# Attention and mixture of experts on one core: in blocks 5 to 14 the maxima of a block are all found in its own max half

### What is the reference?

```python
xn = layernorm(x)                      # x: 32 sequences x 256 tokens x 128
q = (xn @ Wq + bq)                     # 16 heads of 8 channels
k = ((xn @ Wk + bk) @ Wl + bl)
v = ((xn @ Wv + bv) @ Wl + bl)
attn = softmax(q @ k.T * scale)        # per head and sequence, 256 x 256
a = (attn @ v) @ Wo + bo
# mixture: 8 experts, the best 2 of each token
h = gelu(xn @ w1[e] + b1[e])           # 128 -> 512
y = h @ w2[e] + b2[e]                  # 512 -> 128
m = layernorm(sum(gate[e] * y[e])) * ln_g + ln_b
out = x + a + m
```

### What does the change do?

Blocks 1 to 4 and block 15 keep their early max units. Blocks 5 to 14 have none: all 16 units are scored as eight pairs in the block's own max half, two pairs in step 0 and one in each of steps 1 to 6. `c_ps`, which is thereby free in the softmax halves of blocks 4 to 13, serves there as a third score buffer, and softmax units are scored two at a time. In blocks 5 to 14 the first side of the maxima is turned in step 3 and the second at unit 1 of the softmax half. Most mixes of expert outputs on VectorE move from max halves to softmax halves, and their normalization to step 2 of the next max half. The strips of the next block are loaded from step 3 on instead of step 1.

```diff
@@ -60,13 +60,16 @@
 STEPS = 7
 PAIR_AT = (0, 2, 3, 4, 5)
-RECIP_AT, STRIPS_AT = 3, 1
-LAST = NB - 1
+OWN_AT = (0, 0, 1, 2, 3, 4, 5, 6)
+RECIP_AT = 3
+LAST, HELPED = NB - 1, 4
 EARLY, EARLY_AT = (0, 2, 4, 1, 3, 5), (1, 3, 5, 8, 10, 12)
 AHEAD = (0, 1, 2, 3)
-V_AT, TURN_AT, Q_AT, K_AT, WO_AT = 0, 2, 6, 9, 12
+V_AT, SIDE_AT, TURN_AT, Q_AT, K_AT, WO_AT = 0, 1, 2, 6, 9, 12
 XG_AT, UP_AT, MT_AT = 14, 15, (6, 13)
@@ -78,11 +81,12 @@
-COMBINE = {("M", 6): (0,), ("M", 7): (1,), ("M", 8): (2,), ("M", 9): (3,), ("M", 11): (4, 5), ("M", 12): (6, 7),
-           ("M", 13): (8, 9), ("M", 14): (10, 11), ("S", 14): (12,), ("S", 15): (13, 14, 15)}
-MIX_STEPS = ((1, 2, 3), (3, 4, 5))
-MIX_AT = {("S", 14): ((4, 6, 8),), ("S", 15): ((0, 1, 2), (3, 4, 5), (6, 7, 8))}
-NORM_M = 14
+COMBINE = {("S", 5): (0,), ("S", 6): (1,), ("S", 7): (2,), ("S", 8): (3,), ("M", 11): (4,), ("S", 11): (5,), ("M", 12): (6,),
+           ("S", 12): (7, 8), ("M", 13): (9,), ("S", 13): (10,), ("M", 14): (11,), ("S", 14): (12,), ("S", 15): (13, 14, 15)}
+MIX_STEPS = ((1, 2, 3),)
+MIX_AT = {("S", 12): ((1, 4, 7), (8, 10, 13)), ("S", 14): ((4, 6, 8),), ("S", 15): ((0, 1, 2), (3, 4, 5), (6, 7, 8))}
+MIX_ALONE = ((4, 8, 13),)
+NORM_S, NORM_M = 2, 14
 ACT_NORM = 12
@@ -106,7 +110,23 @@
     return sum(b * T >= t for t, _ in GROUPS) - 1
-MT_STEPS = (2, 6)
+def has_early(b):
+    return 0 < b <= HELPED or b == LAST
+def three_buffers(b):
+    return not has_early(b + 1)
+def mT_steps(b):
+    return (2, 6) if has_early(b) else (3,)
+def strips_at(b):
+    return 1 if has_early(b + 1) else 3
 def unit(n):
@@ -117,6 +137,8 @@
     if b == 0 or b >= LAST:
         return {}
+    if not has_early(b):
+        return {at: tuple(n for i, a in enumerate(OWN_AT) if a == at for n in (2 * i, 2 * i + 1)) for at in OWN_AT}
     first = len(EARLY)
     assert first + 2 * len(PAIR_AT) == UNITS
     return {at: (first + 2 * i, first + 2 * i + 1) for i, at in enumerate(PAIR_AT)}
@@ -124,7 +146,7 @@
 def early_units(b):
-    if b >= NB:
+    if b >= NB or not has_early(b):
         return {}
     if b < LAST:
         return {at: (n,) for at, n in zip(EARLY_AT, EARLY)}
@@ -244,7 +266,7 @@
         a_ps, b_ps = ab_ps[:, 0, :], ab_ps[:, 1, :]
         def soft_banks(b, n):
-            if b < NB - 1:
+            if not three_buffers(b):
                 return s_ps[:, n % 2]
             return c_ps[:, :, :] if n % 3 == 2 else s_ps[:, n % 3]
@@ -421,14 +443,14 @@
                     load_num(b - 1)
                     return
                 for i in range(1, STEPS):
-                    for side in range(2):
-                        if i == MT_STEPS[side]:
+                    for side, at in enumerate(mT_steps(b)):
+                        if i == at:
                             store_m(b, side)
                     if i <= len(qs) - 1 or i == len(qs) == SHARE[LAST - 1]:
                         after_tile(qs[i - 1])
                     if i == 1:
                         load_num(b - 1)
-                    if i == MT_STEPS[0] + 1:
+                    if i == mT_steps(b)[0] + 1:
                         load_m(b, 0)
                     if i == RECIP_AT:
                         store_r(b - 1)
@@ -436,12 +458,16 @@
                             store_out(c)
                     if i == RECIP_AT + 1:
                         load_r(b - 1)
-                load_m(b, 1)
+                if has_early(b):
+                    load_m(b, 1)
             def soft_half(b):
                 qs = tiles_of(b)
                 if len(qs) and b != LAST - 1:
                     after_tile(qs[-1])
+                if b > 0 and not has_early(b):
+                    store_m(b, 1)
+                    load_m(b, 1)
                 if b >= LAST:
                     store_r(b - 1)
                     load_r(b - 1)
@@ -639,7 +665,6 @@
             work("M", LAST - 1)
             rstd2_of(12)
             gather(15)
-            finish_block(10)
             finish_block(11)
             rstd2_of(13)
             residual(NB - 2)
@@ -760,8 +785,8 @@
                         gelu(qs[i])
                         if 0 < i < len(qs) - 1:
                             take_xg(qs[i + 1])
-                    if 0 < b < LAST and STRIPS_AT <= i < STRIPS_AT + 4:
-                        load_qk(b + 1, i - STRIPS_AT)
+                    if 0 < b < LAST and strips_at(b) <= i < strips_at(b) + 4:
+                        load_qk(b + 1, i - strips_at(b))
             def soft_half(b):
                 if b == 0:
@@ -1144,10 +1169,9 @@
                             ln1_nmr(4 * batch + i - 1)
                         if 4 <= i < 7:
                             take_z(4 * batch + i - 4)
-                    if i == MT_STEPS[0]:
-                        take_mT(b, 0, b_ps)
-                    if i == MT_STEPS[1]:
-                        take_mT(b, 1, a_ps)
+                    for side, at in enumerate(mT_steps(b)):
+                        if i == at:
+                            take_mT(b, side, ab_ps[:, 1 - side, :])
                     for n in units.get(i, ()):
                         take_max(b, n, s_ps[:, n % 2])
                     if i == STEPS - 1:
@@ -1157,6 +1181,9 @@
                         recip(b - 1)
                     if 0 < i < len(qs) or i == len(qs) == SHARE[LAST - 1]:
                         take_y(qs[i - 1])
+                    if i == NORM_S:
+                        for c in COMBINE.get(("S", b - 1), ()):
+                            normalize(c)
                     if batch is not None:
                         if i < 4:
                             ln1_stats(4 * batch + i)
@@ -1189,6 +1216,8 @@
                 for n in range(UNITS):
                     if n == V_AT and b + 1 < NB:
                         take_v(b + 1)
+                    if n == SIDE_AT and b > 0 and not has_early(b):
+                        take_mT(b, 1, b_ps)
                     for m in early.get(n, ()):
                         take_max(b + 1, m, c_ps)
                     if n % 4 == 3 and b != ACT_O:
@@ -1214,7 +1243,7 @@
                     if b == NB - 1 and n in NMR2_AT:
                         nmr2_of(NMR2_AT[n])
                     for k, c in enumerate(cs):
-                        at = MIX_AT["S", b][k]
+                        at = MIX_AT.get(("S", b), MIX_ALONE)[k]
                         if n in at:
                             mix(c, at.index(n))
@@ -1390,10 +1419,15 @@
                     pe.wait_ge(m_loaded[0], b * 16 + 16)
                 if n == UNITS // 2:
                     pe.wait_ge(m_loaded[1], b * 16 + 16)
-                if b == NB - 1 and n >= 3:
+                if three_buffers(b) and n >= 3:
                     pe.wait_ge(exp_done, b * UNITS + n - 2)
-                elif b == NB - 1 and n == 2:
-                    pe.wait_ge(max_done, NB * UNITS)
+                elif three_buffers(b) and n == 2:
+                    if b == 0:
+                        pe.wait_ge(z_ready, 8)
+                    elif b < NB - 1:
+                        pe.wait_ge(gelu_done, FC * FIRST[b + 1])
+                    else:
+                        pe.wait_ge(max_done, NB * UNITS)
                 elif n >= 2:
                     pe.wait_ge(exp_done, b * UNITS + n - 1)
                 elif b < LAST:
@@ -1527,12 +1561,14 @@
                 for i in range(STEPS):
                     if 0 < i < k:
                         up(qs[i], None)
-                    if i == MT_STEPS[0]:
+                    if i == mT_steps(b)[0]:
                         b_free = make_mT(b, 0, b_ps, b_free)
-                    if i == MT_STEPS[1]:
+                    if i in mT_steps(b)[1:]:
                         a_free = make_mT(b, 1, a_ps, a_free)
                     for m in units.get(i, ()):
-                        if m < len(EARLY) + 2:
+                        if not has_early(b) and m < 2:
+                            pe.wait_ge(exp_done, (b - 1) * UNITS + UNITS - 2 * m)
+                        elif has_early(b) and m < len(EARLY) + 2:
                             pe.wait_ge(exp_done, (b - 1) * UNITS + UNITS - 1 + m % 2)
                         else:
                             pe.wait_ge(max_done, b * UNITS + m - 1)
@@ -1562,9 +1598,9 @@
                 if SHARE[b] and b != LAST - 1:
                     b_free = down(FIRST[b + 1] - 1, b_free)
                 for n in range(UNITS):
-                    if b < NB - 1 and n + 2 < UNITS:
+                    if not three_buffers(b) and n + 2 < UNITS:
                         soft_scores(b, n + 2)
-                    if b == NB - 1 and n % 2 == 0 and n + 2 < UNITS:
+                    if three_buffers(b) and n % 2 == 0 and n + 2 < UNITS:
                         soft_scores(b, n + 2)
                         soft_scores(b, n + 3)
                     for m in early.get(n, ()):
@@ -1579,9 +1615,14 @@
                     if n == XG_AT and first_tile is not None:
                         b_free = turn_first_xg(first_tile, b_free)
```

(7 more changed lines are left out.)

### What did one profiled run look like?

One profiled execution on the slowest core, in us unless ns is written; L12 is line 12 of the kernel. 1 busy time (PEld: TensorE's weight loads), 2 busy tenths in 40 slices (PEclk: granted clock), 3 DMA queues, 4 the chain that ended last, 5 costly groups with the idle time before them and its releaser, 6 DMA issues.

```text
span 941.0 us, 19766 instructions
## 1 busy us (share of the span) xinstructions
PE 809.3 (86%) x7149; PEld 583.5 (62%) x7149; DVE 624.5 (66%) x1238; ACT 493.5 (52%) x800; POOL 363.3 (39%) x368
## 2 busy tenths in 40 slices
PE   5678889888999899989989998998999999976874
PEld 4654675755857567675757666585775857554433
DVE  7875646866567655566656665664668877786683
ACT  4315557355665555636565564646556565632463
POOL 3274110056476002754505010103627072426754
PEclk9558999979999899999999999999999999995577
DMA  5779964846646457585655648375674857552122
GB/s 169 234 219 290 284 197 160 259 139 173 177 150 181 135 141 202 148 225 171 176 154 160 191 126 205 108 181 148 189 217 126 243 178 178 165 125 74 45 51 89
DMA packets 109822, 159.49 MB, mean 169 GB/s; under 512 B 20016, under 2 KB 60592, under 8 KB 109728
## 3 DMA queue, kind: packets, MB, share of 16 engines
q1 hardware_dynamic: 83120, 106.42, 39.3%
q10 hardware_dynamic: 18416, 35.02, 13.6%
q0 software_dynamic: 8192, 16.79, 6.3%
HBM read 94.87 MB, written 65.36 MB: 170 GB/s over the span
## 4 chain that ended last, share of the span: by engine, by line
PE 51%; DVE 18%; issue 13%; DMA 6%; POOL 5%; ACT 3%; SPq 2%; ACTq 1%; POOLq 0%; DVEq 0%
PE ab_ps L1465 14%; PE c_ps L1452 13%; PE ab_ps L1419 7%; DVE mx L1016 6%; POOL xs_dram L542 5%; PE s_ps L1406 3%; PE s_ps L1380 2%; PE ab_ps L1262 2%; DVE o_sb L1038 2%; DMA xs_dram<-prob 2%; PE ab_ps L1429 1%; PE ab_ps L1264 1%; PE ab_ps L1263 1%; PE ab_ps L1369 1%; PE c_ps L1380 1%
## 5 line engine op out<-in xcount | busy, mean ns | idle before, releaser
L728 ACT ACTIVATE prob<-s_ps 128x1024 f32<-128x1024 f32 x251 | 248.6, 1024 | 145.0 <-PE s_ps L1406 144.9
L1016 DVE TENSOR_REDUCE mx<-s_ps 128x4 f32<-128x1024 f32 x160 | 187.6, 1215 | 41.0 <-PE s_ps L1380 40.9
L721 ACT ACTIVATE h<-c_ps,w_buf 128x256 f32<-128x256 f32 x340 | 136.5, 471 | 148.5 <-PE c_ps L1452 148.3
L1452 PE MATMUL c_ps<-xgT,w_buf 128*128 128x256 f32 x680 | 168.7, 392 | 28.0 <-issue 15.8
L1465 PE MATMUL ab_ps<-w_all,h 128*128 x1360 | 176.3, 285 | 10.5 <-DVE mT L1024 5.6
L1465 PEld LDWEIGHTS ab_ps<-w_all,h 128*128 128x128 f32 x1360 | 164.6, 198 | 18.3 <-issue 16.4
L1452 PEld LDWEIGHTS c_ps<-xgT,w_buf 128*128 128x128 f32 x680 | 125.1, 194 | 50.6 <-issue 21.9
L1419 PE MATMUL ab_ps<-prob,V 128*16 128x256 f32 x2048 | 148.0, 410 | 8.1 <-ACT prob L728 3.9
L542 POOL DMA_INDIRECT xs_dram<-xn,dest x128 | 123.9, 968 | 53.7 <-issue 37.6
L558 POOL DMA_INDIRECT yg<-y_dram,dest x128 | 122.8, 959 | 42.6 <-issue 37.2
L570 POOL TENSOR_TENSOR num<-num,rden 128x512 f32<-128x512 f32 x15 | 19.1, 1271 | 292.4 <-DMA rden<-r_dram 292.4
(11 more groups left out here) (172 smaller groups left out, 864.9 us busy)
## 6 DMA issues: line engine op xcount, KB each, us to landing
w_buf<-wrec SPq DMA_DIRECT2D x85, 322.0 KB, 4.7
q_dram<-q_hl SPq DMA_DIRECT2D x48, 256.0 KB
k_dram<-k_hl SPq DMA_DIRECT2D x48, 256.0 KB, 2.7
Ks<-k_dram ACTq DMA_DIRECT2D x64, 192.0 KB
Qs<-q_dram ACTq DMA_DIRECT2D x60, 192.0 KB
xg<-xs_dram SPq DMA_DIRECT2D x85, 128.0 KB, 4.2
y_dram<-ysb SPq DMA_DIRECT2D x85, 128.0 KB
xs_dram<-yg ACTq DMA_DIRECT2D x10, 512.0 KB, 6.9
```

The lines of the kernel that those rows point to most:

```text
L721: nc.scalar.activation(h[:, q % 2, c, :], c_ps[:, c // 2, c % 2 * TS:(c % 2 + 1) * TS], ACT.Gelu, bias=w_buf[:, q % WB, B1 + c:B1 + c + 1] ...
L728: nc.scalar.activation(prob[:, n % PSLOTS], soft_banks(b, n), ACT.Exp, scale=SCALE).then_inc(exp_done, 1)
L1016: nc.vector.tensor_reduce(mx[:, 2 * s:2 * s + 2, 4 * g + j:4 * g + j + 2].rearrange("p u j -> p j u"), banks.rearrange("p j (u k) -> p j u ...
L1452: last = nc.tensor.matmul(c_ps[:, c // 2, c % 2 * TS:(c % 2 + 1) * TS], w_buf[:, q % WB, c * P:(c + 1) * P], xgT[:, q % 2, :], start=True, ...
```

### What were the times without the change?

| | us |
|---|---|
| median of three runs | 938.51 |
| lowest, highest | 935.77, 947.02 |
| the profiled execution's own time | 942.74 |
| its span | 941.0 |
| TensorE matmuls busy (86% of the span) | 809.3 |
| VectorE busy (66%) | 624.5 |
| ScalarE busy (52%) | 493.5 |
| GpSimd busy (39%) | 363.3 |
| share of TensorE, VectorE, DMA in the chain that ended last | 51%, 18%, 6% |

### What did the forecast say?

TensorE was taken to bound the middle blocks. Max halves add 43 us and softmax halves give back 30 us, a sum of +13 us: 951 us, slower by 1.3%, with a range of 926 to 972 us.

### Faster or slower?

Change in run time: +7.3%.

The changed kernel takes 1009.53 us in the median of four runs (1004.50 to 1028.83), against 937.15 us for the kernel before: a ratio of 1.073, with a 95% interval of 1.064 to 1.083. It is slower, and by more than five times what was forecast. The profiled execution is the longest of the four, 1028.83 us with a span of 1027.1 us, so its sums stand about 2% above the median.

The account below looks back on a forecast made before the run.

Parts of the forecast that it names:

- TensorE bounds both halves, and little is to be had from its idle time: Middle blocks: TensorE busy 23.27 of 24.90 us (max half), 24.61 of 26.90 us (softmax half); about 3.9 us idle per block.
- Step 0: the second pair waits for VectorE, 2.9 us a block: Max halves, step 0: second pair waits until VectorE has reduced the first; next tile's matmuls begin about 2.9 us later.
- The end of the half, and 43 us for all max halves: Second softmax score waits 2.36 us for last reductions; per block 3.8 us (seven tiles), 5.3 us (six); 43 us with block 14.
- Block 14: Its max half: six reductions more and one mix fewer, some 3 us added.
- The softmax halves give back 3 us each, 30 us: Ten softmax halves: six reductions and lone score products leave, scores in overlapping pairs; 3 us saved each, 30 us.
- the moved turn and load: Softmax halves: second side's transposition gives 0.6 us back; its serial turn, later load and the mixes keep much idle time.
- The strongest way to the other side, all idle time leaves the softmax halves: Three buffers also take all 2.3 us of idle from each softmax half: 52 us saved against 43, time near 929 us.
- The later strips have slack and cost nothing: Loading the next block's strips later has slack and costs nothing.

### Why was the prediction wrong?

The main cause of the slowdown: the change lines up hand-overs that were hidden before, so that TensorE, the bounding engine, waits at them for VectorE and for the maxima's way through DRAM, and runs part of its products at a lower clock. The max halves hold three pairs more with two buffers, the last reductions and the turned maxima stand right ahead of what needs them, and in the softmax halves new waits take back the work that left. In the profile of the changed kernel the max halves of blocks 5 to 14 take 337.2 us against 276.0, the softmax halves of blocks 4 to 13 289.3 us against 272.2. Of these 78 us, 47 are idle time of TensorE (100.4 us against 53.8), and 32 are nearly the same number of products taking longer at the lower clock. With TensorE given filler products in two waits, so that it ran near the full clock, and 19 us of delay by the fillers themselves taken off, the max halves were still 51 us longer and the softmax halves 2 us shorter. So the waits and the order of the work are about 50 of the 70 us, and the lower clock some 19 us; both are estimates from that one kernel, 1010.0 us with 19 us taken off against 1009.5 us and 938 us, and good to some 5 us.

Point by point:

- **TensorE bounds both halves, and little is to be had from its idle time.** Right: it had 3.9 us of idle time per block. What followed from it, that the block could become much slower when hand-overs are added, was not drawn.
- **Step 0: the second pair waits for VectorE, 2.9 us a block.** Right: 3.0 us in each of ten blocks. But it isn't 30 us to be had back. With that pair moved behind the next up product, the kernel took 1010.2 us: the down product of step 1 then started 1.2 us late, and TensorE waited longer for the maxima ahead of the softmax scores (17.6 against 14.8 us in sum).
- **The end of the half, and 43 us for all max halves.** The mechanism was right in part and the size short: 61 us in that profile, about 50 us near the full clock. In one six-tile block it was 5.6 us (24.90 to 30.53) against 5.3 forecast, but what ended the wait of 2.67 us there was the load of the first side's maxima, which the forecast did not name, and not the last reductions; in the four six-tile blocks these waits were 14.8 us. What the sum also lacked was the moved normalization: VectorE waited in step 2 for GpSimd's reciprocal deviations and TensorE behind it, 12.9 us in four blocks. Block 14 took 8.2 us instead of 3.
- **The softmax halves give back 3 us each, 30 us.** This is the step that failed: they became 17 us longer in that profile, and gave back 2 us near the full clock. The work did leave: with the fillers, near the full clock, TensorE was busy 22.07 us in the half of a six-tile block against 24.61 before, and 18 us less in all ten. But the forecast had the moved turn and load keep much of the idle time, and they added to it. In the changed kernel the turn of the second side waits behind V in the shared bank (7.9 us in sum), weighings wait for VectorE's copies (13.7 us), and in seven-tile blocks the ninth unit waits for the maxima's way through DRAM (10.6 us); before, these came to 2.3 us together, and the early units' waits that left were 12.6 us. The softmax half of block 4 shows the saving without that cost: its early units went too, its second side is still turned in the max half, and it became 3.2 us shorter (29.2 to 26.0), as forecast. With three other waits mended (the second pair out of step 0, the normalization later, the first side's load ahead of the tile's transfers), putting the turn back at the end of the max half took the softmax halves from 292.2 to 266.0 us, 6 us less than before the change against 30 us forecast, and cost the max halves 16 us. With the three pairs' work left out instead, but for a small stand-in each, the kernel took 983.2 us, 17 us less than with that work.
- **The strongest way to the other side, all idle time leaves the softmax halves.** It went the opposite way: idle time in the softmax halves rose from 23.6 to 41.5 us.
- **The later strips have slack and cost nothing.** Doubtful. In the kernel before, with nothing but the later strips, the load of the second side's maxima followed its store after 9.1 us instead of 3.3 in the median; that kernel took 5.8% longer, but for another reason, since its early units wait for the strips, 3.9 us in each of ten blocks. With nothing but the second side's turn moved to the softmax half no ninth unit waited for the maxima; with the turn in its old place and late strips, three other waits mended, these waits were 10.8 us. This points to the later strips for the 10.6 us of them in the changed kernel. No run put the strips back in the changed kernel, so what they cost there isn't shown.
- **The clock.** The prediction had no term for it. In the changed kernel TensorE was at the lower of its two levels, 1.2 GHz, for about 102 us of these blocks, against 11 us before; filler products in its waits brought that down to 33.5 us. The Trainium skill, "TensorE: Matmul & The Clock Gate", section "HAM oscillation — how this bites in real kernels", describes a kernel whose waits for DMA return TensorE to the half clock again and again, and counts half of the time at that clock as lost; by this the 91 us more would be 46 us, an estimate. The trace agrees that it happens, and with about that price where the clock can be told apart: with the fillers the low clock in the softmax halves alone fell from 61 to 17 us, and they became 18.8 us shorter (289.3 to 270.5), 0.43 us for each. Over all these halves the longer products came to 32 us, less than the 46.

What stays open: the single parts that were undone returned 10 us (three waits together), 12 us (the turn's place) and 17 us (the pairs' work), each with an interval of several us, and no one kernel had all of them. Some 30 us were not recovered by any. The trace spreads them over waits for VectorE's reductions, its copies, the maxima's loads and the lower clock; how they divide wasn't settled. The later strips and the moved mixes were not undone in any run of the changed kernel; with the mixes where the change puts them and the turn put back, the softmax half of the six-tile block took 24.94 us against 26.90 before, so there they cost nothing that shows.

### What carries over to other kernels?

Taking work off the bounding engine shortens a stretch only as far as no new hand-over takes the time back: price each step that is moved in with the waits that it will meet there before a saving is counted. Here six early units cost a softmax half some 3 us (29.2 against 26.0 us in block 4); as three pairs more behind two buffers, with what moved along with them, they lengthened each max half by about 5 us near the full clock, and the moved turn took the 3 us back. When a pair of score and reduction is moved, ask of each step how long the bounding engine then has nothing else to do, and what else was moved ahead on the engine that it waits for.

### What did the runs show of the hardware?

Short waits were often followed by the lower clock, but not always. After waits of 1.51 and 0.63 us in step 0 the granted clock was 0.50 and an up product took 3.78 instead of 1.96 us. The same waits stand in step 0 of all ten blocks: in six the up product took 3.35 to 3.78 us, in the other four 1.99 us. In the kernel before with late strips, 38.9 us of waits went with 126 us at the lower clock, from the softmax half of block 4 to that of block 13. The Trainium skill, "TensorE: Matmul & The Clock Gate", section "The HAM clock gate (the "warmup" mystery)", says that the clock is gated by how busy the engine has been recently; the kernel with filler products in two waits of the max half agrees: the granted clock of the softmax half behind it was 1.00 instead of 0.83.

The clock's mean over the span says little of the time. The kernel before had spans of 934.0 us at a mean of 0.952 and 932.6 us at 0.915. The changed kernel's shortest run had 1002.8 us at 0.906, close to the 0.91 of the kernel before with 941.0 us. So two runs at about the same mean clock were 62 us apart.

The store of the maxima took longer beside late loads of the strips: in the kernel before, the load that waits for it followed after 3.3 us in the median, and after 9.1 us with the strips of the next block loaded two steps later. What they compete for isn't shown.

A down product started 1.2 us late with all that it is seen to need long done, in each of ten blocks, once a pair that waits was placed just ahead of it. What held it isn't shown.
